# Turned probabilities copied out of PSUM by whole heads instead of by halves

**Trace summary.** How to read it: one execution, slowest core, us unless ns; L and a number is a source line. 1 busy time by engine, 2 the same in 40 slices (tenths; PEclk the granted TensorE clock), 3 DMA queues, 4 the chain that set the end, 5 groups by cost and what they waited for, 6 DMA issues and landing times.

```text
span 340.6 us, 7647 instructions; the slowest of 8 cores (334.7 to 340.6 us)
## 1 busy us (share of the span) xinstructions
PE 318.4 (93%) x2966; PEld 247.1 (73%) x2966; DVE 223.5 (66%) x540; ACT 213.8 (63%) x381; POOL 176.5 (52%) x111
## 2 busy tenths in 40 slices
PE   7879999999999999999999996999798999999993
PEld 7646877667777777777766675687697888888872
DVE  5577446677767976778878883454855557564557
ACT  3258754578777988779778994488443545445420
POOL 1006999778888888999878768023641000000000
PEclk9999999999999999999999999899999999999998
DMA  6999970576766977677678991202500342310003
GB/s 131 320 301 282 329 276 0 166 211 180 195 183 184 271 224 203 185 210 211 197 211 222 246 280 50 105 2 64 184 4 13 110 125 68 117 64 0 0 0 123
DMA packets 15443, 53.20 MB, mean 156 GB/s; under 512 B 1968, under 2 KB 1968, under 8 KB 15280
## 3 DMA queue, kind: packets, MB, share of 16 engines
q1 hardware_dynamic: 15408, 52.72, 52.0%
HBM read 51.67 MB, written 1.05 MB: 155 GB/s over the span
## 4 chain that ended last, share of the span: by engine, by line
PE 72%; DVE 8%; DMA 7%; POOL 4%; ACT 4%; issue 3%; SPq 1%; DVEq 0%; ACTq 0%
PE ps_pT L467 15%; PE ps_s L623 10%; PE ps_x L414 8%; PE ps_ctx L496 7%; PE ps_s L458 7%; PE ps_pT L614 6%; DMA wqk_raw<-in_wqk 4%; DMA row<-in_bias 3%; PE ps_ctx L424 3%; PE ps_x L614 3%; PE ps_ctx L614 3%; PE ps_x L424 3%; PE ps_x L521 2%; POOL wv L367 1%; POOL wo L352 1%
## 5 line engine op out<-in xcount | busy, mean ns | idle before, releaser
L373 POOL TENSOR_TENSOR row<-row,maskneg 128x1024 f32<-128x1024 f32 x64 | 136.7, 2149 | 24.7 <-DMA row<-in_bias 22.8
L1051 ACT ACTIVATE row<-row,negmax 128x1024 f32<-128x1024 f32 x64 | 73.6, 1151 | 3.3 <-DVE negmax L818 2.7
L467 PE MATMUL ps_pT<-ident,row 128*128 128x128 f32 x512 | 71.5, 280 | 2.0 <-ACT probT L659 1.3
L467 PEld LDWEIGHTS ps_pT<-ident,row 128*128 128x128 f32 x512 | 54.7, 141 | 19.1 <-issue 14.3
L659 ACT COPY probT<-ps_pT 128x512 f32<-128x512 f32 x80 | 45.1, 585 | 29.3 <-PE ps_pT L467 28.1
L818 DVE CUSTOM_DVE_ANT_0 row<-ps_s,row,half_max 128x512 f32<-128x512 f32 x64 | 44.9, 740 | 20.3 <-PE ps_s L458 20.3
L623 PE MATMUL ps_s<-w_part,u 128*128 128x512 f32 x192 | 46.2, 390 | 1.3 <-DVE u L945 1.3
L814 DVE CUSTOM_DVE_ANT_0 row<-ps_s,row 128x512 f32<-128x512 f32 x64 | 41.4, 685 | 7.3 <-PE ps_s L458 7.3
L623 PEld LDWEIGHTS ps_s<-w_part,u 128*128 128x128 f32 x192 | 35.8, 188 | 9.3 <-DVE u L945 1.9
L414 PE MATMUL ps_x<-xT,wqk 128*128 128x512 f32 x132 | 37.0, 410 | 1.3 <-DVE xT L732 1.1
L496 PE MATMUL ps_ctx<-probT,vst 128*32 128x128 f32 x1024 | 34.4, 275 | 0.3 <-ACT rbT L1062 0.2
(11 more groups left out here) (145 smaller groups left out, 404.6 us busy)
## 6 DMA issues: line engine op xcount, KB each, us to landing
row<-in_bias SPq DMA_DIRECT2D x64, 512.0 KB, 5.0
w_raw<-in_W SPq DMA_DIRECT2D x16, 512.0 KB, 3.3
xin<-in_x SPq DMA_DIRECT2D x4, 512.0 KB, 10.0
ada<-in_W_ada SPq DMA_DIRECT2D x4, 512.0 KB, 11.2
wqk_raw<-in_wqk SPq DMA_DIRECT2D x4, 512.0 KB, 9.1
wv_raw<-in_Wv SPq DMA_DIRECT2D x1, 1024.0 KB, 17.0
wo_raw<-in_Wo SPq DMA_DIRECT2D x4, 256.0 KB, 8.3
out<-out_sb SPq DMA_DIRECT2D x4, 256.0 KB, 2.0
```

Of the source, the lines that this page charges most:

```text
L373: pool.tensor_tensor(row[s % RING][:], row[s % RING][:], maskneg[:, un % NT, :], ALU.add).then_inc(mask_added, 1)
L467: tr = pe.transpose(ps_pT[half][:, m * P:(m + 1) * P], row[s % RING][:, kt * P:(kt + 1) * P], ident[:])
L1051: act.activation(row[s % RING][:], row[s % RING][:], ACT.Exp, scale=-1.0, bias=negmax[:, s:s + 1], accum_out=rowsum[:, un % 2, j:j + 1]).t ...
```

**Timings so far.**

| | before |
|---|---|
| median of 3 runs | 341.39 us (340.5 to 342.87) |
| the profiled execution's own time | 342.38 us |
| span of its slowest core (all cores) | 340.6 us (334.7 to 340.6) |
| TensorE busy | 318.4 us, 93% |
| VectorE busy | 223.5 us, 66% |
| ScalarE busy | 213.8 us, 63% |
| GpSimd busy | 176.5 us, 52% |
| copies of turned halves on ScalarE | 80, 585 ns each |
| copies of turned halves on VectorE | 48, 686 ns each |

**Task.**

```python
q = (x @ Wq + bq).reshape(B, S, N_HEAD, HEAD_DIM).transpose(0, 2, 1, 3)   # B 4, S 1024, 16 heads of 32
k = (x @ Wk + bk).reshape(B, S, N_HEAD, HEAD_DIM).transpose(0, 2, 1, 3)
v = (x @ Wv + bv).reshape(B, S, N_HEAD, HEAD_DIM).transpose(0, 2, 1, 3)
scores = jnp.einsum('bhqd,bhkd->bhqk', q / math.sqrt(HEAD_DIM), k)
scores = scores + attention_bias
scores = jnp.where(src_mask, -jnp.inf, scores.astype(jnp.float32))
probs = jax.nn.softmax(scores, axis=-1).astype(v.dtype)
ctx = jnp.einsum('bhqk,bhkd->bhqd', probs, v)
```

**Modification.** The two PSUM buffers become the two halves of one tensor of 1024 columns. For the first 60 of the 64 steps one engine copies a whole head in one instruction, once all eight transposes are done: VectorE takes the steps with s % 8 in (3, 5, 7), ScalarE the other five of eight. TensorE waits for this one copy before the first transpose of the next head. The last four steps (the last unit) are copied by halves as before, five of those on ScalarE and three on VectorE. Each engine's place for a head's copy in its own order stays where it was.

```diff
@@ -155,7 +155,8 @@
     out_sb = put(at_v, "out_sb", [P, NT, D])
 
     ps_s = [nc.alloc_psum_tensor(f"ps_s{j}", [P, CH], F32) for j in range(GH)]
-    ps_pT = [nc.alloc_psum_tensor(f"ps_pT{r}", [P, CH], F32) for r in range(2)]
+    ps_turn = nc.alloc_psum_tensor("ps_pT", [P, 2 * CH], F32)
+    ps_pT = [ps_turn[:, r * CH:(r + 1) * CH] for r in range(2)]
     ps_x, ps_ctx = (nc.alloc_psum_tensor(n, [P, CH], F32) for n in ("ps_x", "ps_ctx"))
     ps_o = [ps_x, ps_x, ps_pT[0], ps_x]
     ps_u = [ps_pT[1], ps_ctx, ps_pT[0], ps_x]
@@ -222,8 +223,11 @@
     def rb_bank(w):
         return ps_ctx[:, P:2 * P] if w < UNITS - 1 else ps_x[:, 0:P]
 
+
+    WHOLE = STEPS - GH
+
     def on_act(s, half):
-        return half == 0 or s % GH == 1
+        return s % (2 * GH) not in (3, 5, 7) if s < WHOLE else half == 0 or s % GH == 1
 
     def part_of(n, p):
         a, i = divmod(n, PROJ)
@@ -461,7 +465,7 @@
             def turn(s):
                 pe.wait_ge(exp_done, s + 1)
                 for half in range(2):
-                    wait_if(pe, pT_out[half], s)
+                    wait_if(pe, pT_out[half if s > WHOLE else 0], s - WHOLE if half == 1 and s > WHOLE else s)
                     for m in range(NK // 2):
                         kt = half * (NK // 2) + m
                         tr = pe.transpose(ps_pT[half][:, m * P:(m + 1) * P], row[s % RING][:, kt * P:(kt + 1) * P], ident[:])
@@ -489,7 +493,10 @@
                     else:
                         pe.wait_ge(cn_done, w)
                 if NK // 2 in tiles:
-                    pe.wait_ge(pT_out[1], GH * (w + 1))
+                    if w < UNITS - 1:
+                        pe.wait_ge(pT_out[0], GH * (w + 1))
+                    else:
+                        pe.wait_ge(pT_out[1], GH)
                 for kt in tiles:
                     for j in range(GH):
                         cols = slice((a * GH + j) * DH, (a * GH + j + 1) * DH)
@@ -502,8 +509,8 @@
                 if t == 0:
                     pe.wait_ge(proj_lo, PROJ * NG)
                 elif t == 2:
-                    for half in range(2):
-                        pe.wait_ge(pT_out[half], STEPS)
+                    pe.wait_ge(pT_out[0], STEPS)
+                    pe.wait_ge(pT_out[1], GH)
                 else:
                     pe.wait_ge(x2_done, t - (t > 2))
                 if t == 3:
@@ -607,7 +614,7 @@
                     pe.wait_ge(w_lo, f + 1)
                     wait_if(pe, u_done, f - len(ps_u) + 1)
                 if lo == 0 and f < len(ps_u):
-                    pe.wait_ge(*((pT_out[1], STEPS), (cn_done, UNITS), (x2_done, NT - 1), (x2_done, NT))[f])
+                    pe.wait_ge(*((pT_out[1], GH), (cn_done, UNITS), (x2_done, NT - 1), (x2_done, NT))[f])
                 pe.wait_ge(h_lo, hi)
                 for kt in range(KT):
                     for x, y in SPLIT:
@@ -654,6 +661,12 @@
                     second(f, t)
         def copy_out(eng, do, s, half):
             un, j = divmod(s, GH)
+            if s < WHOLE:
+                if half == 0:
+                    eng.wait_ge(pT_ready, 2 * s + 2)
+                    wait_if(eng, pv_done, un - 1)
+                    do(probT[un % 2][:, j], ps_turn[:].rearrange("p (k q) -> p k q", q=P)).then_inc(pT_out[0], 1)
+                return
             eng.wait_ge(pT_ready, 2 * s + half + 1)
             wait_if(eng, pv_done, un - 1)
             do(probT[un % 2][:, j, half * (NK // 2):(half + 1) * (NK // 2), :],
@@ -829,9 +842,10 @@
                 wait_if(dve, c_lo, w - NCN + 1)
                 dve.tensor_tensor(cn[:, w % NCN, :], ps_ctx[:, 0:P], rbT[:], ALU.mult).then_inc(cn_done, 1)
 
-            def out_of(s, half):
-                if not on_act(s, half):
-                    copy_out(dve, dve.tensor_copy, s, half)
+            def out_of(s):
+                for half in range(2):
+                    if not on_act(s, half):
+                        copy_out(dve, dve.tensor_copy, s, half)
 
             lns2 = [0]
 
@@ -882,7 +896,7 @@
                 softmax_in(g, 0)
                 softmax_in(g, 1)
                 if w1 is not None:
-                    out_of(GH * w1 + 2 * half, 1)
+                    out_of(GH * w1 + 2 * half)
                     if half == 1:
                         inverse(w1)
                 if g == HALVES - 1:
@@ -892,7 +906,7 @@
                 if g < 2:
                     add_bv(5 + g)
                 if w1 is not None:
-                    out_of(GH * w1 + 2 * half + 1, 1)
+                    out_of(GH * w1 + 2 * half + 1)
                 if w3 is not None and g < HALVES - 1:
                     finish_context(w3)
                 if g in PROJ_AT and PROJ_AT[g][2] == PROJ_MM:
@@ -900,14 +914,14 @@
                 if g == HALVES - 1:
                     residual(0)
 
-            out_of(STEPS - 4, 1)
-            out_of(STEPS - 3, 1)
+            out_of(STEPS - 4)
+            out_of(STEPS - 3)
             inverse(UNITS - 1)
             normalise_h(0)
             residual(1)
-            out_of(STEPS - 2, 1)
+            out_of(STEPS - 2)
             finish_context(UNITS - 2)
-            out_of(STEPS - 1, 1)
+            out_of(STEPS - 1)
             normalise_h(1)
             low_h(0)
             finish_context(UNITS - 1)
```

**Outcome.** Change in run time: +2.0%.

The kernel became slower: 348.21 us median (347.32 to 348.59, 4 runs) against 340.94 us (339.79 to 342.87, 4 runs) on the same chip, a ratio of 1.0203 with a 95% interval of 1.0168 to 1.0238. That is 6.9 us by the ratio. Times here are medians of executions in the chip's faster state: one execution of a kernel among the experiments, with a die at a granted clock of 0.82, took 378.31 us and is not counted.

What follows compares the result with a forecast made beforehand. The order of TensorE's instructions was taken as the bound, so waits put into it are paid. Terms 7.5 + 1 - 2.3 = 6.2 us slower gave a forecast of 347.5 us, range 341.5 to 353.

Steps and rivals of the forecast that it cites:

- The copy's length: Whole-head copy out of PSUM: 1.015 us on ScalarE, from 1053 ns for 1024 elements and 623 for 512; VectorE about 1.2.
- The price of one release: Between two heads: 1.19 us from transposes' end to next head against 0.94 us of cover, so 0.25 us lost.
- in each of the 30 passes: Passes that turn a pair of heads: 0.25 us lost in each of the 30, 7.5 us in all.
- what the forecast held against itself: Earlier VectorE softmax lets scores run ahead, 0.25 us hides behind existing waits: about 338 us; faster by over 1%, chance 0.12.
- some 1 us for VectorE's long copy: Last quarter, without projections: VectorE's copy of about 1.2 us sticks out in about four passes, costing 1 us.
- 2.3 us back from the shorter wait for VectorE's softmax: Ahead of the scores: VectorE no longer copies between softmax parts two and three, so 2.3 us of waiting falls to perhaps nothing.
- VectorE's copy sticks out by some 0.3 us: Last quarter, without projections: VectorE's copy outlasts its cover by some 0.3 us in about four passes, 1 us.
- the fixed costs saved: Fewer copies: ScalarE saves some 5 us (43 copies for 80), VectorE 4 us, both off the path.

**Why the prediction was right, and where a step missed.**

The forecast was 347.5 us, slower; 348.21 were measured. The main cause is the one it named: TensorE must now wait for the end of a whole head's copy before it may start on the next head, and the copy no longer fits behind the one context group in between. From the end of one head's transposes to the next head it is 1.20 us in a pass where it was 0.95 (a pass is one turn of the loop of 32: scores, a head, context, a head), and the idle time ahead of the transposes went from 2.0 to 10.2 us. The cause that the forecast did not have is the order of VectorE: the multiplication of the finished context now stands behind a 1.23 us copy, and TensorE waits for it too. A run that eases both shows that they are the cause: with two projection matmuls put between the heads, and the multiplication moved ahead of VectorE's copy, the changed kernel took 342.2 us, a ratio of 1.0054 to the kernel before instead of 1.0203, with the copies and the release still by whole heads.

**The copy's length** was forecast as 1.015 us on ScalarE and about 1.2 on VectorE; they measured 1015 and 1224 ns. **The price of one release** was forecast as 0.25 us: the even passes from 4 to 22, in which projections still run, took 0.24 us longer.

**The count was wrong: "in each of the 30 passes".** The forecast charged the 0.25 us to all passes alike. Of the 19 passes 4 to 22 only the ten even ones and four of the odd pay it. In the other five the kernel before already waited some 0.22 us between the heads, for a copy that VectorE made between two softmax parts; the profile hides it in the busy time of the group of transposes, 1.30 us instead of 1.09. There the long copy of ScalarE is no later than the short one of VectorE was. (So what the forecast held against itself, that waits hidden today would swallow the new ones, did happen, in these five passes.) That term is 3.4 us for passes 4 to 22, where 0.25 times 19 passes would be 4.75. The two passes before any context group, 2 and 3, have no cover at all: they wait 1.19 us each, where 0.33 and 0.95 showed before, and cost 0.6 us together, nearly all of it in pass 2.

**The last passes were sized wrong.** For passes 23 to 30, nearly all without projections, the terms were 0.25 us each, some 1 us for VectorE's long copy and 2.3 us back from the shorter wait for VectorE's softmax, 0.7 us in all. They cost 3.3 us: 0.6 came back in pass 23, and 24 to 30 lost 3.9. The waits for the softmax did vanish, 2.3 us before and 0.2 after; no run separates how much of that is VectorE being earlier and how much is TensorE coming later. But the step "VectorE's copy sticks out by some 0.3 us" looked only at the next head's transposes. Behind that copy stood VectorE's multiplication of the finished context, and TensorE waited for it 0.42 us once and 0.70 us three times; then 0.5 us in two passes and 0.3 in one for the copy, and 0.18 for the other head. When the last 20 steps were put back to halves alone, passes 24 to 30 took 35.2 us instead of 38.6 (34.7 before the change), and the kernel 345.35 us. The waits are stacked, not single: with only the multiplication moved ahead of the copy, all four of its waits went, 2.5 us, but the passes gained 1.4, as TensorE then waited for the copy itself and for another result.

The sum came close because errors cancel in part: passes 4 to 22 were charged 1.4 us too much, passes 23 to 30 2.6 too little, and 2, 3 and 31 together 0.5 too little. By undisturbed cores the loss is 7.9 us, for a forecast sum of 6.2.

**That the fixed costs saved are worth nothing**, as they lie off the path, held. ScalarE made 43 copies for 80, 41.5 us for 46.8 (38 x 1.015 + 5 x 0.585 against 80 x 0.585), and VectorE 25 for 48, 29.0 us for 32.9, and no wait of TensorE became shorter by it but those for the softmax. The Trainium skill, "Advanced Engine Details and Errata", section "The Read-Write Bubble", says that a ScalarE or VectorE instruction pays a bubble between instructions, that tiles of 512 or 1024 elements lessen it, and that one instruction may read several PSUM banks. The trace agrees that one large instruction costs less than two: two copies of 512 took 2 x 585 = 1170 ns on ScalarE, one of 1024 took 1015, so 155 ns were saved each time. The Trainium skill, "Perfetto Trace Analysis", section "Matmuls", says that matmul groups should rotate through PSUM banks so that the copy out of one overlaps the next group. The trace agrees: before, the first half was copied in 0.59 us beside the context group and the next head started without a wait; with both halves as one unit, that overlap is lost, and the 0.24 us of each even pass are its price.

**A short copy is no safe release either.** With the old half copies but a wait for both of them, the kernel took 347.7 us, where I had expected 342.5. From the first to the last scores it lost 4.9 us: nothing in the last passes, 1.0 in passes 2 and 3, 0.5 in the even ones from 4 to 22 together, and in the nine odd ones from 5 to 21 0.5 us five times and 0.24 us four times. In the five, VectorE came to its 0.68 us copy only after two softmax parts. (The rest of the longer time came in part from waits for GpSimd and from a lower clock in the tail, and no trace ties these to the copies.) So the release by whole heads costs time by itself, and short copies do not make up for it. What counts is when the last copy ends; length is one way to be late and place is the other.

**What to carry to other kernels.**

Fewer and larger copies out of PSUM save a fixed cost on the copying engine, here 155 ns, but tie up the buffer until the whole copy is out. Before buffers are joined, compare (last transpose to end of copy, signal included) with the work that the matmul engine has in between, pass by pass, as passes with less of it lose more. Then look at what stands behind the longer copy in the order of its own engine: here a 0.28 us instruction behind a 1.23 us copy cost the matmul engine 2.5 us of waits in four passes, of which 1.4 us came back when it was moved ahead. And check that the wait you expect is not there already, hidden in the busy time of a group of matmuls.

**What the runs showed of the hardware.**

One core can pay for a single stall twice. In the profiled execution of the kernel before, GpSimd was late on five of the eight cores with the operands of the first output projection, and TensorE waited 0.5 to 3.0 us for them, longest on core 1. The rows there, the windows from 196 to 220 us and the group (core 1):

```profile
...
204.00:212.00 8.00, 4.99 (x74) 4.02 (x67) 3.28 (x10) 4.46 (x10) 7.47 (x8) 1.00 0.12 46
212.00:220.00 8.00, 8.00 (x72) 5.97 (x70) 2.84 (x8) 2.27 (x4) 0.00 (x0) 0.79 0.35 133
...
```

```profile
...
211.62 4.58 PE L521 MATMUL ps_x<-wo,ctx 128*128 128x512 f32 x12 [2.97 <-POOL ctx L358]
...
```

TensorE stood idle for 2.97 us on core 1. Then the granted clock fell to a mean of 0.79 over the next 8 us, in part at the lower of its two levels (1.2 GHz instead of 2.4), and the twelve matmuls took 4.58 us; on core 5 of the same execution, with no stall, they took 2.98. The stall cost 3.0 us and the clock 1.6 more, and the core's span was 340.6 us against 335.1. On core 7, idle there for 1.23 us, the clock did not fall (1.00 from 208 to 216 us), and the twelve took 3.00. In the changed kernel no core had this stall: all eight needed 174.4 to 174.5 us from the first transposes to the last, for 166.6 to 171.4 before. That is one reason why the spans of undisturbed cores differ by 7.9 us and the times of the slowest cores by 6.9 to 7.3; others have no tie to the change that the traces show. A core can start late (3 us on the slowest core after). And the clock can fall once more in the tail: from 240 to 290 us it was 0.97 on one core before and on five after, and these took about 1.5 us longer from the last output group to the end. With the two projection matmuls moved in the kernel before, four cores had that too, so it is no mark of the whole copies; what brings it about stays open.
